# An attention kernel of four layers: the first slot's maxima in two groups with loads by batch, the first layer's values as 13 more columns of its text product, and four matmuls of zeros at the start

**Profiler page.** The page is one execution under the profiler, slowest core; times in us unless marked ns, Lnnn a source line. Parts: engine busy times, 40 slices in busy tenths (PEclk is TensorE's granted clock), DMA queues, the critical chain, the costliest instruction groups (busy, mean ns, idle before and its releaser), DMA issues.

```text
span 660.3 us, 12760 instructions
## 1 busy us (share of the span) xinstructions
PE 566.1 (86%) x4416; PEld 378.6 (57%) x4416; DVE 375.4 (57%) x1461; ACT 383.5 (58%) x977; POOL 160.5 (24%) x209
## 2 busy tenths in 40 slices
PE   5357899999999999999767778888898899898885
PEld 3124577768777777777434445455555565564552
DVE  0276433362435335432966999987877877767121
ACT  1102365676557657655856777786656756556561
POOL 4200100013002100401374575751411211202021
PEclk9655599999999999999689999899989999999998
DMA  7682611420151023002203132423533514300000
GB/s 197 136 205 45 171 13 29 100 65 15 42 158 19 28 55 71 1 8 60 65 8 91 35 96 52 105 62 76 128 68 73 131 47 98 76 27 2 25 12 10
DMA packets 56862, 44.66 MB, mean 68 GB/s; under 512 B 4176, under 2 KB 54464, under 8 KB 56592
## 3 DMA queue, kind: packets, MB, share of 16 engines
q1 hardware_dynamic: 56800, 43.85, 28.3%
HBM read 26.21 MB, written 17.62 MB: 66 GB/s over the span
## 4 chain that ended last, share of the span: by engine, by line
PE 62%; DVE 16%; ACT 9%; issue 4%; DMA 4%; POOL 3%; SPq 1%; DVEq 0%; POOLq 0%; ACTq 0%
PE bank L675 20%; PE bank L654 11%; PE bank L683 8%; DVE negmax L1081 7%; PE bank L701 5%; PE bank L609 5%; PE bank L594 4%; ACT probs L873 4%; PE bank L729 4%; DVE bank L1108 2%; PE bank L771 2%; DVE bank L1096 2%; DMA qstack<-q_dram 1%; DVE rest L1162 1%; DMA xT<-in_xT 1%
## 5 line engine op out<-in xcount | busy, mean ns | idle before, releaser
L1081 DVE TENSOR_REDUCE negmax<-bank 128x2 f32<-128x154 f32 (+5 forms) x640 | 202.2, 369 | 55.1 <-PE bank L594 45.9
L873 ACT ACTIVATE probs<-bank 128x512 f32<-128x512 f32 x280 | 153.7, 595 | 47.0 <-PE bank L609 29.6
L675 PE MATMUL bank<-text,probs 128*128 128x256 f32 x640 | 157.5, 391 | 1.1 <-ACT bank L905 1.1
L675 PEld LDWEIGHTS bank<-text,probs 128*128 128x128 f32 x640 | 117.5, 191 | 30.9 <-issue 9.8
L905 ACT ACTIVATE bank<-bank 128x256 f32<-128x256 f32 x160 | 59.7, 374 | 82.2 <-PE bank L675 82.2
L609 PE MATMUL bank<-qstack,kstack 54*128 54x256 bf16 (+1 forms) x640 | 64.8, 280 | 33.2 <-ACT probs L873 14.7
L594 PE MATMUL bank<-kstack,qstack 48*128 48x256 bf16 x640 | 68.1, 290 | 21.8 <-DVE negmax L1081 12.2
L609 PEld LDWEIGHTS bank<-qstack,kstack 54*128 54x128 bf16 (+1 forms) x640 | 20.1, 94 | 81.8 <-ACT probs L873 44.3
L1329 POOL TENSOR_TENSOR steered<-steered,semk 128x512 f32<-128x512 f32 x40 | 51.2, 1282 | 44.6 <-ACT steered L852 44.6
L654 PE MATMUL bank<-probs,vals_wide 128*32 128x256 f32 (+1 forms) x640 | 60.7, 388 | 0.8 <-ACT outT L852 0.8
L1316 POOL TENSOR_TENSOR qsplit<-rest,qsplit 80x512 bf16<-80x512 f32 x16 | 18.5, 1155 | 153.7 <-ACT qsplit L852 153.7
(11 more groups left out here) (107 smaller groups left out, 708.0 us busy)
## 6 DMA issues: line engine op xcount, KB each, us to landing
kstack<-k_dram SPq DMA_DIRECT2D x32, 240.0 KB
qstack<-q_dram SPq DMA_DIRECT2D x32, 240.0 KB, 4.5
k_dram<-ksplit SPq DMA_DIRECT2D x16, 240.0 KB, 3.3
q_dram<-qsplit SPq DMA_DIRECT2D x16, 240.0 KB, 2.4
k_dram<-ksplit SPq DMA_DIRECT2D x16, 160.0 KB, 2.6
q_dram<-qsplit SPq DMA_DIRECT2D x16, 160.0 KB, 2.0
k_dram<-ksplit SPq DMA_DIRECT2D x16, 80.0 KB, 2.1
q_dram<-qsplit SPq DMA_DIRECT2D x16, 80.0 KB, 1.6
```

Of the source, the lines that this page charges most:

```text
L675: ins = mm(out[:, qt * E:(qt + 1) * E], probs[:, n % 8, c, qt * P:(qt + 1) * P], text[:, KT * batch(s) + c, :], start=(c == 0), stop=(c == ...
L873: nc.scalar.activation(probs[:, n % 8].rearrange("p c q -> p (c q)"), source, ACT.Exp, scale=SCALE).then_inc(probs_ready, 1)
L1081: return nc.vector.tensor_reduce(dst[:, :, g:z], src[:, :, lo:hi].rearrange("p s (g k) -> p s g k", g=z - g), AX.X, ALU.max, negate=True)
```

**Starting point.**

| | us |
|---|---|
| median of three runs | 664.97 (663.96 to 665.96) |
| the profiled execution's own time | 662.09 |
| its span | 660.3 |
| TensorE busy in the span | 566.1 (86%) |
| VectorE busy | 375.4 (57%) |
| ScalarE busy | 383.5 (58%) |
| GpSimd busy | 160.5 (24%) |

**Computes.**

```python
q = heads(hidden_states @ W_q)
k_t, v_t = heads(text_ehs @ W_k), heads(text_ehs @ W_v)
probs_t = softmax(einsum('bhsd,bhtd->bhst', q, k_t) * attn_scale)
text_out = einsum('bhst,bhtd->bhsd', probs_t, v_t)
attn_scores = einsum('bhsd,bhnd->bhsn', q, k_ip) * attn_scale
qsem = l2norm(einsum('bhst,bte->bhse', probs_t, text_ehs))
sem = einsum('bhse,bne->bhsn', qsem, l2norm(ip_ehs))
probs_ip = softmax(attn_scores + 0.5 * sem) * spatial_mask
out = (text_out + einsum('bhsn,bhnd->bhsd', probs_ip, v_ip)) @ W_out + b_out + hidden_states
```

**Change tried.** Layer 0's `values_product`, its copies out, transposes and normalisation by hop go. Each head's 8 values, mark and 4 image dots stand instead as 13 columns behind the 256 of the text, in a ring of four copies of it, and `text_product` makes 269 columns at a time. GpSimd places the columns, VectorE copies the 13 results of each half out, and the results take banks 4, 6 and 7 in turn, one half of the queries in each. Slot 0's maxima go to the stack in two groups, quads 0 and 1 and then 2 to 4. Ahead of the first exponential stand four quads instead of eight; slot 0 has nine (4 to 12) instead of five. `x`, the context and `wq` are loaded by batch or layer, two of these loads from ScalarE's queue, and four float32 matmuls of zeros (512 columns) run on TensorE ahead of all else.

```diff
+COLS = D + 1 + NIP0
+RING = 4
+TEXT_BANKS = (4, 6, 7)
...
-def score_quad(s, j):
-
-    g = s * QUADS + j - 2
-    return g // QUADS + 2, g % QUADS
+FIRST_QUADS = {-2: [[], [], [0], [1], [2]], -1: [[3], [], [], [], []], 0: [[4, 5], [6, 7], [8, 9], [10], [11, 12]]}
+
+
+def score_units(s, h):
+
+
+    j, u = divmod(h, 4)
+    quads = FIRST_QUADS[s][j] if s in FIRST_QUADS else [s * QUADS + j + 8] if s > 0 else []
+    if h % 2 < len(quads):
+        a, k = divmod(quads[h % 2], QUADS)
+        return [(a, k, u - u % 2 + i) for i in range(2)] if a < SLOTS else []
+    return []
...
+def max_groups(a):
+
+    return [(0, 2), (2, QUADS)] if a == 0 else [(0, QUADS)]
...
-    "filling": dict(K=[1], Q=[4]),
-    "before": dict(K=[1], M=[14], NORM=[12], V=[9], VIP=[12], Q=[15]),
+    "filling": dict(K=[1], Q=[3], M=[16]),
+    "before": dict(K=[1], V=[5], NORM=[7], VIP=[7], Q=[9]),
+    "first": dict(K=[2], V=[11], M=[4, 13], Q=[18]),
...
+SPLIT_FIRST = {-2: [(15, 0, 0)], -1: [], 0: [(3, 0, 1), (11, 1, 0)]}
...
-        keys["LATE"] = [("T", last, n, qt) for n in range(1, len(t_rounds(layer(last)))) for qt in range(QT)]
+        if layer(last) > 0:
+            keys["LATE"] = [("T", last, n, qt) for n in range(1, len(t_rounds(layer(last)))) for qt in range(QT)]
...
+        if following:
+            keys["M"] = [("M", following, 0)]
+    if s == -2:
+        keys["M"] = [("M", 0, 0)]
+    if s == 0:
+        keys["M"] = [("M", 0, 1), ("M", 1, 0)]
...
-        text = sb("text", [P, B * KT, E])
+        early_late = sb("early_late", [P, 2 * RING * KT * (E + 16)])
+        text = early_late[:].rearrange("p (b r c e) -> p b r c e", b=2, r=RING, c=KT)
+        outT = early_late[:, 0:H // 2 * S].rearrange("p (u q) -> p u q", u=H // 2)
...
+            def load_ctx(b):
+                sp.dma_start(ctxT[:, :, b * T:(b + 1) * T], t["ctxT"][:, :, b * T:(b + 1) * T])\
+                    .then_inc(loaded_ctx[b], 16)
+
+            def load_x(b):
+                sp.dma_start(xT[:, :, b * S:(b + 1) * S], t["xT"][:, :, b * S:(b + 1) * S]).then_inc(loaded_x[b], 16)
+
             load(wk[0][:], "wk0", loaded_wk[0])
-            sp.dma_start(ctxT[:, :, 0:T], t["ctxT"][:, :, 0:T]).then_inc(loaded_ctx[0], 16)
-            load(wq[:], "wq", loaded_x)
-            load(xT[:], "xT", loaded_x)
+            load_ctx(0)
+            for half in range(2):
+                sp.dma_start(kstack[64 * half + ROWS:64 * half + ROWS + 6, 0].rearrange("r s t -> r (s t)"),
+                             t["marks0"]).then_inc(k_loaded[0], 16)
+            load_ctx(1)
+            load_x(1)
+
+            def load_text(b):
+
+                for c, rows in enumerate((P, P - NIP0)):
+                    src = t["text"][0:rows, KT * b + c].unsqueeze(1).broadcast_to([rows, RING, E])
+                    sp.dma_start(text[0:rows, b % 2, :, c, 0:E], src).then_inc(loaded_text[b % 2], 16)

             def load_later(s):

-                if s == FIRST:
-                    for b in range(1, B):
-                        sp.dma_start(ctxT[:, :, b * T:(b + 1) * T], t["ctxT"][:, :, b * T:(b + 1) * T])\
-                            .then_inc(loaded_ctx[b], 16)
+                if s == FIRST + 1:
                     for name, dst in (("segmask", segmask), ("ident", ident), ("identb", identb),
                                       ("spatial", spatial), ("bo", bo)):
                         load(dst[:], name, loaded_const)
                     load(wv[0][:], "wv0", loaded_w[0])
-                if s == FIRST + 1:
+                if s == FIRST + 2:
+                    for b in range(2, B):
+                        load_ctx(b)
+                        load_x(b)
+                    sp.wait_ge(text_zeroed, 1)
+                    for b in range(2):
+                        load_text(b)
+                    sp.dma_start(wq[:, 1:NL], t["wq"][:, 1:NL]).then_inc(loaded_wq[1], 16)
                     load(wo[:], "wo", loaded_wo)
-                    load(text[:], "text", loaded_text)
...
-                if s != FIRST + 1:
-                    load_later(s)
+                load_later(s)
+                if s == -1:
+                    maxima_to_stack(0, 0)
+                if s == 0:
+                    maxima_to_stack(0, 1)
                 if s + 3 < SLOTS:
                     keys_to_stack(s + 3)
                 if s < -1:
                     queries_to_stack(s + 3)
-                if s == FIRST + 1:
-                    load_later(s)
-                if 0 <= s + 1 < SLOTS:
-                    maxima_to_stack(s + 1)
+                if 2 <= s + 1 < B:
+
+                    sp.wait_ge(y_full, s * H * QT)
+                    load_text(s + 1)
+                if 0 < s + 1 < SLOTS:
+                    maxima_to_stack(s + 1, 0)
...
-                if h == 0:
-
-                    pe.wait_ge(m_loaded[batch(s)], 32 * (layer(s) + 1))
+                for g, (j0, _) in enumerate(max_groups(s)):
+                    if h == 4 * j0:
+
+                        pe.wait_ge(m_loaded[batch(s)], 32 * groups_loaded(s, g))
...
             def text_product(s, h):

                 n = s * H + h
-                if n >= 2:
-
-                    pe.wait_ge(y_free, n - 1)
-                elif n == 0:
-                    pe.wait_ge(text_masked, 1)
+                if h == 0:
+                    pe.wait_ge(loaded_text[batch(s) % 2], 32 * (batch(s) // 2 + 1))
+                if n == 0:

                     pe.wait_ge(hop_taken[6], plan.hops_on_6_before_text)
+                    pe.wait_ge(s_free, max(i for i, b, _ in plan.unit.values() if b == 4) + 1)

                 pe.wait_ge(probs_ready, plan.exps[n])
-                out = bank[6 + n % 2]
+                pe.wait_ge(vals_placed, n // 2 + 1)
                 for qt in range(QT):
+                    m = n * QT + qt
+                    if m >= len(TEXT_BANKS):
+                        text_left(pe, m - len(TEXT_BANKS) + 1)
+                    out = bank[TEXT_BANKS[m % len(TEXT_BANKS)]]
                     for c in range(KT):
-                        ins = mm(out[:, qt * E:(qt + 1) * E], probs[:, n % 8, c, qt * P:(qt + 1) * P],
-                                 text[:, KT * batch(s) + c, :], start=(c == 0), stop=(c == KT - 1))
-                ins.then_inc(y_full, 1)
+                        ins = mm(out[:, 0:E + COLS], probs[:, n % 8, c, qt * P:(qt + 1) * P],
+                                 text[:, batch(s) % 2, n % RING, c, 0:E + COLS], start=(c == 0), stop=(c == KT - 1))
+                    ins.then_inc(y_full, 1)
...
-                        if s == 0:
-                            pe.wait_ge(loaded_x, 16 * 2)
+                        if l == 0:
+                            pe.wait_ge(loaded_x[b], 16)
+                        if b == 0:
+                            pe.wait_ge(loaded_wq[min(l, 1)], 16)
...
+            pe.wait_ge(warm_zeroed, 1)
+            for _ in range(4):
+                mm(bank[0][:], probs[:, 0, 0, 0:P], probs[:, 0].rearrange("p c q -> p (c q)"), start=True, stop=True)
...
-                        score_pair(s, h, exp, a, k, u, 0 <= a < SLOTS)
+                    u = h % 4
+                    units = score_units(s, h)
+                    if h % 2 == 0 or units:
+                        score_pair(s, h, exp and h % 2 == 0, units)
                     done = behind(s, h)
                     if done:
-                        if u == values_step(s):
+                        if u == values_step(s) and layer(done[0]) > 0:
...
+            act.dma_start(wq[:, 0], t["wq"][:, 0]).then_inc(loaded_wq[0], 16)
+            act.dma_start(xT[:, :, 0:S], t["xT"][:, :, 0:S]).then_inc(loaded_x[0], 16)
...
-                act.wait_ge(y_full, n + 1)
                 for qt in range(QT):
-                    y = bank[6 + n % 2][:, qt * E:(qt + 1) * E]
-                    ins = nc.scalar.activation(y, y, ACT.Square, accum_out=norm2[:, s % 2, qt, h:h + 1])
-                ins.then_inc(y_free, 1)
+                    m = n * QT + qt
+                    act.wait_ge(y_full, m + 1)
+                    y = bank[TEXT_BANKS[m % len(TEXT_BANKS)]][:, 0:E]
+                    nc.scalar.activation(y, y, ACT.Square, accum_out=norm2[:, s % 2, qt, h:h + 1]).then_inc(y_squared, 1)
...
-                        if u == (values_step(s) + 1 if s < B else values_step(s)):
+                        if u == values_step(s) and layer(done[0]) > 0:
...
+            def copy_text(s, h):
+
+                n = s * H + h
+                for qt in range(QT):
+                    m = n * QT + qt
+                    dve.wait_ge(y_squared, m + 1)
+                    nc.vector.tensor_copy(taken_out[:, qt, h], bank[TEXT_BANKS[m % len(TEXT_BANKS)]][:, E:E + COLS])\
+                        .then_inc(y_copied, 1)
+
+            def normalise_text(s):
+
+                dve.wait_ge(y_copied, (s + 1) * H * QT)
+                link(nc.vector.reciprocal(rsum[:, :, :, 0], taken_out[:, :, :, D]))
+                if s:
+
```

(115 more changed lines are left out.)

159 lines of the change are left out of this document (78 added, 81 removed).

**Estimate beforehand.** TensorE was taken to bound layer 0, and the chain to the first exponential, mostly VectorE's maxima, the start. 665.0 - 20.1 (layer 0) - 11.1 (start) + 3 (new waits) = 637 us, 8 times in 10 between 624 and 653.

**After the run.** Run time went up by 0.84%.

The kernel became slower: a median of 670.89 us (667.59 to 673.65, four runs) against 664.47 us; the ratio is 1.0084 with a 95% interval of 1.0043 to 1.0124. The profiled execution took 673.65 us with a span of 671.8. Executions of one kernel differ here by up to three per cent, the longer ones at a lower granted clock of TensorE, so the ratios leave out those over 1.5% above their kernel's fastest, and stretches of two traces are compared with their clocks beside them.

The account below looks back on a forecast made before the run.

Parts of the forecast that it names:

- The start of the pipeline: Ahead of layer 0, from the load of x to the first exponential's scores: net 11 us less, moved units' cost included.
- TensorE's work in layer 0: Layer 0: values' product and transposes go, 28.1 us; 13 more text columns add 8.0 us; 20.1 us less.
- The copies and placements land on VectorE and GpSimd, which have room: Layer 0: the added work fits on VectorE, busy 12.75 of 35 us, and GpSimd; TensorE sets the pace.
- The 3 us that the forecast set aside for all new waits: Given back for text loads ahead of the maxima's DRAM trip and three banks needing square and copy before reuse: 3 us.
- The contrary case: Layer 0's three-bank ring: 80 heads hold TensorE 0.45 us each, 36 us back, about 670 us; slower given 0.04.
- 13.6 us less ahead of the first exponential: Before layer 0: 10.6 us from 16 units leaving, some 3 us from loads by batch and a warmer clock.
- The zeros: At the start: a warmer clock, together with loads by batch, brings the first query projection some 3 us forward.
- the 2.5 of the moved units: Slot 0: the 16 moved units cost TensorE about 2.5 us, at half the slow clock's 0.16 us a matmul.

**Why the prediction was wrong.**

The forecast was 637 us, 28 us faster; the kernel took 670.9 us, 5.6 us slower by the ratio (0.84% of 664.5). The main cause is that VectorE hands the text product's banks back late: TensorE lost 18.6 us in layer 0 waiting for VectorE's copies of 13 columns, and with these copies alone moved to ScalarE 4.8 us of waits were left, the text products took 220.9 us instead of 234.9 and the kernel 0.9797 (0.9703 to 0.9891) of the time before, instead of 1.0084. The start of the pipeline, which was to become 11 us shorter and became 1.9 us longer, is the second. Point by point:

- **TensorE's work in layer 0: right, with one term a little small.** The forecast took off 28.1 us for the values' product and its transposes and added 8.0 us for 13 more columns. The text matmuls grew by 9.1 us (157.5 to 166.6).
- **"The copies and placements land on VectorE and GpSimd, which have room": this step failed.** It read room from VectorE's busy share, 12.75 of 35 us. VectorE has room in time, but works in order: its copy of a half, due as soon as ScalarE has squared it, stands behind the remainders of keys and queries (0.8 and 1.1 us of TensorE's wait each time), behind a softmax made ahead for layer 1 (1.5 us) or behind the maxima of layer 1's first scores (1.7 us), and each of these waited for ScalarE in turn, for 2.2 to 3.4 us. Before the change TensorE waited 0.8 us for VectorE in all of layer 0. The 3 us that the forecast set aside for all new waits, those behind the text's loads included, were 18.6 us for this one alone. Not all of that is VectorE's order: in three waits, 5.0 us, VectorE stood ready and ScalarE's square was late behind its own table loads, and about as much, 4.8 us, stays when ScalarE makes the copies. That leaves at most 13.6 us to VectorE's order, close to the 14.0 us by which the text products then become shorter. The Trainium skill says in "TensorE: Matmul & The Clock Gate", section "Architectural detail: the array is 16× 32×32, not 1× 128×128", that the queues of ScalarE and VectorE are strict FIFO; the trace agrees: two copies that were due, and a third by the end, stood behind one operation that waited 2.15 us for ScalarE.
- **The contrary case was named; its mechanism was right in kind, its size half.** The prediction said that 0.45 us a head at the ring of three banks, with VectorE's copy behind its maxima, would bring 36 us back and the time to 670 us, and gave a slower kernel 4 in 100. It was 18.6 us, 0.23 us a head, and layer 0's maxima were not what the copies stood behind. That the time came out at that figure is luck: the start and the clock made up the rest. That it is VectorE's order and not the number of banks is shown by the run with ScalarE's copies: same three banks, and 4.8 us of waits.
- **The start: the mechanism was right, the sum was not.** The forecast had 13.6 us less ahead of the first exponential. The first scores did come 3.4 us earlier, and 16 units did leave the stretch. But the first group's maxima, ready at 35.7 us, were stored by SyncE at 54.9 us, behind the loads of the text, TensorE waited 6.0 us for them, and the first exponential came 3.4 us earlier in all. Slot 0 then took 12.9 us instead of 7.6 to its first text product, with two quads of maxima at a time on VectorE, for which TensorE waited 4.1 us there, at a granted clock of 0.50 as before the change, so that product came 1.9 us later than before. With the maxima's DMAs on ScalarE's queue it came at 68.4 us, 9.4 us earlier than in the change, in an execution whose clock rose early, and at 72.9 us, 4.9 us earlier, in one at a clock of 0.50 that had ScalarE's copies besides; with the queue alone the ratio fell to 1.0014 (0.9973 to 1.0055). Moving the store ahead of the loads in SyncE's own queue did not do (1.0076, 1.0028 to 1.0124): TensorE then waited 5.4 us for the second group. The Trainium skill says in "DMA: Bandwidth & Descriptors", section "Issuing engines are not separate DMA queues", that issuing on several engines saves only the time on the sequencer, usually little. Here that time was most of it: from ScalarE the store was issued 18.7 us earlier, because SyncE was held by its own issues, one of them for 6.1 us, and it landed 6.7 us faster.
- **The zeros: no effect at the end.** The keys' first projection took 2.4 us with them and 4.6 us without, and the last text product started at 312.7 and 312.4 us.
- **The clock behind layer 0 was not in the forecast.** The profiled executions differ there by 8.3 us (350.8 and 359.1), at a granted clock of 0.95 and 0.91 with the same work. Over all eight profiled executions of this study that part takes 349.6 us at a clock of 0.96, 350.8 at 0.95, 358.0 and 358.1 at 0.92, 359.1 at 0.91 and 362.4 to 363.8 at 0.89: its length follows the clock. In the timed runs the change's four show a mean clock of 0.905 to 0.924 over the whole span, and the longest time lies at the lowest. How much of the 5.6 us is this part can't be read from single executions, but the timed ones give an estimate: 18 later executions of the kernel before, with a mean clock between 0.905 and 0.924 over the span, took 667.2 us on average, and the change's four in the same range 670.8. That is 3.6 us at a like clock, near the 3.2 us that the two traces differ by up to the end of layer 0, and leaves some 2 us for the clock. Nor is it settled why the clock differs: in all profiled executions with two groups of maxima it is 0.92 or less, in the two with one group (the kernel before, and the change with slot 0's maxima in one group again) 0.95 or more, but single runs of the latter show low clocks too.

The profiled executions differ by 1.9 us at the start, 1.3 us in the text products and 8.3 us behind them, 11.5 us in all (671.8 - 660.3). Where the forecast had 17.6 us less in the text products (20.1 less the 2.5 of the moved units), the waits for VectorE's copies took 18.6 us.

**What to carry to other kernels.**

Before work is moved to an engine with a low busy share, ask what stands ahead of it in that engine's order and what that waits for; a buffer that the busiest engine needs back should be freed by the engine that last reads it, as here ScalarE right behind its own square. In the same way a small DMA on the critical path is as late as the issues ahead of it in its engine's queue: an earlier result gains little if its store stands behind bulk loads, and reordering one queue can move the wait to the next transfer in it, as it did here. A wait that a trace puts down to one engine may have been made by the engine that this one waited for: ask whether the releaser itself stood idle. Count the end of a stage, not its start: 7 us gained at the first exponential were 1.2 us at the end of layer 0.

**What the runs showed of the hardware that was not expected.**

- A DMA's issue can hold its engine for long: SyncE's issue of `wq`'s later layers took 6.07 us and one of the text's 4.37 us, where other issues of such loads took 0.4 to 0.7 us. The 16 DMA engines were busy for 0.91 of the time between 40 and 48 us and 0.55 between 48.0 and 54.4, so their share alone does not tell the longest issue.
- A copy of 128 x 13 values from a bank costs a median of 171 ns on VectorE and 174 ns on ScalarE, where ScalarE's square of 128 x 256 takes a mean of 371.
- The same matmuls behind layer 0 were granted between 0.89 and 0.96 of the full clock in different profiled executions, and the part took 350 to 364 us accordingly. Several kernels with other layer 0s share a level almost to the digit (358.0 and 358.1 us; 362.4, 363.6 and 363.8). In one of the early stretches, 48.0 to 54.8 us, the granted clock was 1.00 in one execution and 0.50 in another: the values' first projection took 1.35 us and 2.50 us.
- The Trainium skill says in "TensorE: Matmul & The Clock Gate", section "Part 1: The HAM clock gate (the "warmup" mystery)", that the throttled state is the default and activity releases it; the durations agree: after 5.6 us of matmuls of zeros the keys' first projection took 2.37 us, and without them, as TensorE's first work, 4.59. The profile's clock column reads 1.00 for both, so the lower level is seen here in the durations alone.
